# Six landed gathers instead of seven ahead of the next round in a graph convolution's message ring

### What is the reference?

```python
def gine_conv(x, edge_index, w1, b1, w2, b2):
    src, dst = (edge_index[0], edge_index[1])
    msg = jax.nn.relu(x[src])                                     # gather
    agg = jax.ops.segment_sum(msg, dst, num_segments=x.shape[0])  # sum by destination
    h = x + agg
    h = jax.nn.relu(h @ w1 + b1)
    return h @ w2 + b2
out = jax.nn.relu(gine_conv(x, edge_index, w11, b11, w12, b12))
out = gine_conv(out, edge_index, w21, b21, w22, b22)
...
```

### What was edited?

Of the eight gathers of a round the last two, and not the last one alone, now count up `got_last`; the first six count up `got`. Pool's wait ahead of round r is thereby for six gathers of round r - 1. TensorE still waits for all eight before it uses a round, with the counts changed to match.

```diff
         def landed(r, h):
 
-            return (r - h) * (16 * (RING - 1) // DEEP) + 16 * (RING - 1)
+            return (r - h) * (16 * (RING - 2) // DEEP) + 16 * (RING - 2)
 
         def last_landed(r, h):
 
-            return (r - h) * (16 // DEEP) + 16
+            return (r - h) * (32 // DEEP) + 32
 
         @block.gpsimd
         def _(pool):
...
                 if r >= 1:
-                    pool.wait_ge(got[(r - 1) % DEEP], ((r - 1) // DEEP + 1) * 16 * (RING - 1))
+                    pool.wait_ge(got[(r - 1) % DEEP], ((r - 1) // DEEP + 1) * 16 * (RING - 2))
                 for k in range(RING):
                     t = r * RING + k
                     pool.indirect_dma_start(msg[:, h * RING + k, :], None, table,
-                                            bass.IndirectOffsetOnAxis(ap=m.GI[:, t:t + 1], axis=0)).then_inc(got[h] if k < RING - 1 else got_last[h], 16)
+                                            bass.IndirectOffsetOnAxis(ap=m.GI[:, t:t + 1], axis=0)).then_inc(got[h] if k < RING - 2 else got_last[h], 16)
```

### What did one profiled run look like?

The page is one execution under the profiler, slowest core; times in us unless marked ns, Lnnn a source line. Parts: engine busy times, 40 slices in busy tenths (PEclk is TensorE's granted clock), DMA queues, the critical chain, the costliest instruction groups (busy, mean ns, idle before and its releaser), DMA issues. The chain is left out here.

```text
span 7023.4 us, 78832 instructions
## 1 busy us (share of the span) xinstructions
PE 3560.2 (51%) x13479; PEld 2532.8 (36%) x13480; DVE 2844.0 (40%) x7047; ACT 1929.0 (27%) x4744; POOL 3547.0 (51%) x3529
## 2 busy tenths in 40 slices
PE   3445555555555545556636760344444441307990
PEld 0133333334433334434525650233333331304660
DVE  4644445422233343433352355344444446611222
ACT  0223223332222232322212210444444441102331
POOL 0066666667655555555677676555555550050005
PEclk9967766667677776667978885677777776558995
DMA  2233333332222222222101110111111111332113
GB/s 65 68 93 87 87 87 90 89 86 33 63 85 80 86 81 82 86 82 42 34 1 28 34 24 4 21 21 20 20 20 21 20 20 3 116 115 103 55 55 115
DMA packets 280603, 407.43 MB, mean 58 GB/s; under 512 B 93991, under 2 KB 197765, under 8 KB 280262
## 3 DMA queue, kind: packets, MB, share of 16 engines
q0 software_dynamic: 142720, 275.10, 16.7%
q1 hardware_dynamic: 137798, 131.50, 5.9%
HBM read 323.82 MB, written 81.61 MB: 58 GB/s over the span
## 5 line engine op out<-in xcount | busy, mean ns | idle before, releaser
L1099 PE MATMUL conv_ps<-conv_msg,conv_S 128*128 128x256 f32 x3328 | 1230.7, 528 | 1234.4 <-DVE ACC L1071 842.9
L1099 PEld LDWEIGHTS conv_ps<-conv_msg,conv_S 128*128 128x128 f32 x3328 | 844.6, 268 | 1619.9 <-issue 1474.6
L1071 DVE TENSOR_TENSOR ACC<-ACC,conv_ps 128x256 f32 x1664 | 701.0, 421 | 1457.5 <-issue 553.9
L845 POOL DMA_INDIRECT edges_by_src<-packed,rank_i x800 | 957.2, 1197 | 388.6 <-issue 255.6
L1022 POOL DMA_INDIRECT conv_msg<-relu_xn_table,GI x832 | 802.8, 965 | 640.5 <-issue 272.3
L1795 POOL DMA_INDIRECT gat_msg<-attn_table,GI x832 | 787.5, 946 | 655.8 <-DVE gat_M L1941 416.4
L1022 POOL DMA_INDIRECT conv_msg<-conv_table,GI x832 | 788.8, 948 | 621.4 <-PE conv_ps L1099 287.4
L1848 PE MATMUL gat_ps<-gat_M,gat_S 128*128 128x260 f32 x1664 | 632.0, 544 | 708.9 <-DVE gat_M L1941 697.8
L1042 ACT ACTIVATE conv_S<-iota_row,LOC 128x128 f32<-128x128 f32 x1664 | 508.0, 388 | 872.6 <-PE conv_ps L1099 511.5
L1848 PEld LDWEIGHTS gat_ps<-gat_M,gat_S 128*128 128x128 f32 x1664 | 436.9, 277 | 813.1 <-issue 726.9
L1902 DVE TENSOR_TENSOR ACC<-ACC,gat_ps 128x260 f32 x832 | 352.4, 424 | 733.2 <-DMA aq_xt<-xrT 516.5
(11 more groups left out here) (377 smaller groups left out, 5131.3 us busy)
## 6 DMA issues: line engine op xcount, KB each, us to landing
expert_in<-router_zrow SPq DMA_DIRECT2D x53, 256.0 KB
experts_xe<-expert_in SPq DMA_DIRECT2D x106, 128.0 KB
expert_out<-experts_y SPq DMA_DIRECT2D x106, 128.0 KB
conv_msg<-relu_xn_table,GI POOLq DMA_INDIRECT x832
conv_msg<-conv_table,GI POOLq DMA_INDIRECT x832
gat_msg<-attn_table,GI POOLq DMA_INDIRECT x832
edges_by_src<-packed,rank_i POOLq DMA_INDIRECT x800
relu_xn_table<-norm_rx SPq DMA_DIRECT2D x49, 128.0 KB
```

Source lines behind the costliest of these rows:

```text
L845: pool.indirect_dma_start(edges, bass.IndirectOffsetOnAxis(ap=m.rank_i[:, j:j + 1], axis=0), m.packed[:, j:j + 1], None).then_inc(sent[g % ...
L1071: nc.vector.tensor_tensor(acc, acc, ps[k % NB][:, 0:D], ALU.add).then_inc(added, 1)
L1099: nc.tensor.matmul(ps[k % NB][:, 0:D], S[:, h % 2, k, :], msg[:, h * RING + k, :], start=True, stop=True).then_inc(summed, 1)
```

### What were the times without the change?

| | |
|---|---|
| median of three runs | 7014.33 us (7011.15 to 7018.0) |
| the profiled execution | 7025.42 us, span 7023.4 us |
| busy share of the span | PE 51%, PEld 36%, DVE 40%, ACT 27%, POOL 51% |
| gathers of the first convolution | 832, issued from 358.0 to 1601.9 us |
| gathers of the second convolution | 832, issued from 1843.0 to 3228.6 us |
| one gather's issue on Pool | median 949 ns in both |

### What happened to the run time?

New time over old: 1.0214, so slower.

The changed kernel takes 7168.27 us (median; 7153.69 to 7180.14) beside 7016.16 us of the kernel before: a ratio of 1.0214, 95% interval 1.0201 to 1.0226. The profiled execution, which is not among these runs, took 7195.95 us; its span is 7193.9 us.

What follows compares the result with a forecast made beforehand. The prediction took Pool to be ahead, with the ring full and TensorE's freeing of it setting the steady pace; only gains at the convolutions' starts and ends, about 5 us in both, would count: 7009 us, range 6985 to 7024.

Steps and rivals of the forecast that it cites:

- The landing wait: Pool's pause between rounds: some 1.05 us of about 1.35 us waits for the seventh gather's landing, expected to vanish in ordinary rounds.
- The small gains at the ends of the convolutions: Where TensorE itself waits for gathers: 0.8 us at the start and 1.5 us at the end of each convolution.
- a pair of rounds keeps its length: Steady rounds, second convolution: Pool's waits alternate, 6.84 us for TensorE, then 1.57 us; time saved at one goes to the other.
- The prediction's own way to a slower time: More gathers in flight land later and starve TensorE: 0.15 us in each of 208 rounds, about 7040 us; slower had chance 0.11.

### Why was the prediction wrong?

**The main cause.** While Pool issues one gather after another, VectorE falls into slow spells: stretches of some 12 us in which its additions, 0.42 us each, hardly come, although the matmuls that they wait for have run. The spells end once Pool stops. Waiting for six landed gathers and not seven took away Pool's short stop of about 1.3 us at the end of a round and left it the stops at which the ring is full. The time that VectorE lost to spells (what its additions came later than undisturbed, and later than their matmuls allowed) rose from 388 to 492 us in the first convolution and from 480 to 532 us in the second. The two convolutions grew by 91 and 56 us, 147 of the 170 us that the two profiled executions lie apart; the medians differ by 152 us. The proof is the other direction: with Pool waiting for all eight gathers, and so stopping 2.6 us after each round, VectorE lost 1 and 0 us, and the kernel took 7001.74 us beside 7033.52 us of the kernel before in the same series, a ratio of 0.9948 (0.9927 to 0.9969). More was not to be had, since Pool then needs 12.5 us a round: the first convolution got longer (1299 us for 1244), the second shorter (1295 for 1386).

**What was right.** The landing wait did vanish: Pool's stops of 0.9 to 2 us at round ends went from 112 to 3. The small gains at the ends of the convolutions came too; in the second one TensorE's wait for the second round went from 3.72 to 2.53 us and Pool's last wait from 4.32 to 2.77 us.

**The step that failed.** The prediction said that a microsecond saved at the landing wait is spent waiting for TensorE one round later, so that a pair of rounds keeps its length. It rests on a true reading, that Pool is ahead and the ring full, but it took the consumers' pace as given, as if Pool's stops had no part in it. The pace was in part Pool's own doing. VectorE, whose additions free the PSUM banks and so the ring, was slowed by the gathers that Pool issued, and it recovered in Pool's stops. The pair of rounds (a 52nd of the convolution's length) grew from 23.9 to 25.7 us in the first and from 26.7 to 27.7 us in the second.

**How the trace shows it.** Losses that lie at most three additions apart are counted here as one spell. Stops are pauses of Pool at round ends, short ones of 0.9 to 2 us and long ones of over 2 us. In the kernel before and in the changed one, 96 to 100% of the spells end within 4 us after a stop of Pool began, where chance would give 17 to 35%, by the share of all time that lies so near; half of them end within 2.1 us (first convolution) and 2.3 us (second) before, and within 2.8 and 3.0 us after the change. In the changed kernel the last addition that still comes in time lies, in half of the spells, 8.5 us (first convolution) and 9.3 us (second) or more behind the first gather after a stop, though VectorE runs different code in the two. That a spell has no length of its own shows in the opening of a convolution: there Pool in the changed kernel issues 40 gathers in a row, over 49 us, and the spell lasts some 38 us, until about 6 us after Pool's first stop began, and costs 31.2 us in the first convolution and 33.5 us in the second, where a later one costs about 10. (In the kernel before it costs 30.7 us in both; stops of up to 1.4 us in it did not end it.)

How the short stops saved time is less clear. They seldom ended a spell: before, 7 of 46 spells in the first convolution and 5 of 52 in the second ended at one, and these had cost 2 to 3 us each; of the short stops that fell into a running spell, 6 of 25 and 3 of 10 ended it within 4 us, of the long ones 38 of 39 and all 46. A spell that ended at a long stop, those of the openings left out, cost little more after than before (9.4 us for 9.0 in the first convolution, 9.9 for 9.4 in the second), but there were more of these: 49 for 38, and 50 for 46. In all, 46 and 52 spells became 51 and 51, and what one costs on average rose from 8.4 to 9.6 and from 9.2 to 10.4 us. Whether a short stop above all cuts some spells short or keeps others from setting in was not separated.

**The sign of it was in the profile before.** VectorE's additions waited 1098 us for "issue" or "remote" (553.9 and 544.1), releasers that are no instruction, and only 359.5 us for TensorE. Part of it is the ordinary 0.27 us between additions (without spells, with eight landed gathers, 177.8 us of "issue" were left and no "remote"); the spells' own cost was 868 us (388 and 480). The prediction passed over that and read Pool's waits for TensorE as the consumers' natural pace. A wait that the profile can't name, with register steps of 0.7 us where the same step elsewhere takes 40 ns, is a stall to be explained before anything is called the limit.

**The rivals.** The prediction's own way to a slower time, gathers that land later and starve TensorE, is not what happened: TensorE's waits for gathers fell from 61.7 to 39.8 us. Nor is it TensorE's changed waits: with those alone, and Pool still waiting for seven, the ratio is 1.0007 (0.9993 to 1.002). Without any landing wait it is 1.0223, about that of waiting for six (1.0214), so the price is that of having no stops but those of the full ring, and not of the number six.

**What is open.** Which shared thing slows VectorE wasn't found. It is not VectorE's alone: in the second convolution of the kernel before, 23 of 115 register steps of SyncE took about 0.7 us or more too, all of them within VectorE's spells (4 in the changed kernel), while none of TensorE's and ScalarE's did. Halving the bytes of each gather left the spells (ratio 1.0242, with the filling of a tile, 3.5 us, at the start of each convolution in it), and so did halving VectorE's loop (1.0225). The Trainium skill, page "SBUF — State Buffer", section "Who interferes with whom", says that VectorE and GpSimd contend for one shared pair of SBUF ports and for nothing else. That does not cover this case: the additions take 421 ns on average before and after, and the steps that become slow are register steps that read no SBUF. The page "Runtime: NRT & Kernel Launch" of the Trainium skill, section "Instruction fetch mechanics", says that a taken branch can stall an engine while its target is fetched; with twice as many jumps back in VectorE's loop the spells were as many (51 and 53 in the two convolutions, 51 and 51 in the changed kernel), so the trace gives that no support. Where Pool stops after every round, VectorE also has idle time in which a slow stretch could pass unseen as time lost; but its register steps aren't slow there either. Of those that ran more than 8.5 us after Pool took up gathers, 3 of 371 took over 0.5 us with eight landed gathers, and 139 of 350 in the changed kernel (8.5 to 12.6 us, both convolutions). Whether it is the time without gathers or that all have landed wasn't separated: with all eight landed, and with six landed and 3.8 us of other work, both were the case. A stop of 1.3 us with all other things as in the changed kernel wasn't tried.

### What carries over to other kernels?

A wait that looks like a pure delay of a producer may be what lets another engine recover; before taking it away, ask what the engines do during it, and vary it in both directions: here six, seven and eight landed gathers gave 1.0214, 1 and 0.9948. That a ring is full shows that its consumer is late, not that the consumer is slow by itself; look first for its waits that no instruction explains, and for what runs beside them.

### What did the runs show of the hardware that I had not expected?

A run of indirect gathers that Pool issues every 1.25 us slows VectorE's instruction stream: in the changed kernel half of the slow spells set in 8.5 us (first convolution) and 9.3 us (second) or more after Pool took up gathers. Some register steps of 40 ns then take about 0.7 us, while the additions themselves stay at 0.42 us; SyncE's register steps can be hit too. VectorE recovers, in the median, 2.1 to 3.0 us after the issue of the last gather ended, and it doesn't while Pool goes on: a run of 40 gathers held it for some 38 us. A stop of 2.6 us per eight gathers is enough to lose no time by it, one of 1.3 us isn't. Gathers of half the bytes do the same.
